# Expert stages written out tile by tile, with TensorE's read of the expert number moved ahead

### Which function is being tuned?

```python
# first expert layer (top 2)
logits = einsum('btd,ed->bte', x, router_w) + router_b
topk_val, topk_idx = top_k(logits, 2)
weights = softmax(topk_val)
h = einsum('btd,efd->btef', x, fc1_w) + fc1_b
h1, h2 = split(h, 2)
y = einsum('bteh,edh->bted', silu(h1) * h2, fc2_w) + fc2_b
out = einsum('bted,bte->btd', y, cw)          # cw: the two weights, zero elsewhere

# second expert layer (top 1)
probs = softmax(t @ gate_W + gate_b)
idx, gw = argmax(probs), max(probs)
hid = gelu(einsum('nd,edf->enf', t, W1) + b1)
out = (einsum('enf,efd->end', hid, W2) + b2)[expert idx] * gw
```

### What was edited?

The engine loop in `tiles` goes: every tile is now emitted as code of its own for TensorE, ScalarE and VectorE, in both stages, with wait values and list addresses that are constants. In TensorE's `emit` the read of the expert number of tile t into a register stands ahead of the turning of tile t+2's rows and of the up products of tile t+1; before, it stood between those and the down products. VectorE's read stays where it was.

```diff
         def tiles(eng, emit, layer, start):
-            N = NE[layer]
-            for t in range(start, RING):
+            for t in range(start, NE[layer]):
                 emit(t, t % RING)
-            with eng.Fori(1, N // RING - 1) as k:
-                for r in range(RING):
-                    emit(RING * k + r, r)
-            for t in range(N - RING, N):
-                emit(t, t % RING)
 
         def within(t, layer):
-            return not isinstance(t, int) or 0 <= t < NE[layer]
+            return 0 <= t < NE[layer]
 
         def ring_count(t, r, base, per):
-            if isinstance(t, int):
-                return per * ((t + base) // RING + 1)
-            return (t - r) * (per // RING) + (per * (base // RING) + per)
+            return per * ((t + base) // RING + 1)
 
         def expert_of(eng, t):
-            return eng.value_load(tile_expert[0:1, bass.ds(t, 1)])
+            return eng.value_load(tile_expert[0:1, t:t + 1])
...
             def emit(t, r):
+                if within(t, layer):
+                    e = expert_of(pe, t)
                 if within(t + 2, layer):
                     turn_rows(t + 2, (r + 2) % RING)
                 if within(t + 1, layer):
                     up(t + 1, (r + 1) % RING)
                 if within(t, layer):
-                    down(t, r, expert_of(pe, t))
+                    down(t, r, e)
```

More of the change, by code:

```diff
@@ L1052, in emit @@
                 per = layer + 1
-                if isinstance(t, int) and 0 <= per * t < E:
+                if 0 <= per * t < E:
                     if t == 0:
@@ L1065, in emit @@
             def emit(t, r):
-                if isinstance(t, int) and t == LIST_AT[layer]:
+                if t == LIST_AT[layer]:
                     last_tiles(dve, layer)
@@ L1082, in emit @@
                     dve.wait_ge(q["down_mm"], t + (base + 1))
-                    if not isinstance(t, int) or t + base >= RING:
+                    if t + base >= RING:
                         dve.wait_ge(tile_out[r], ring_count(t, r, base - RING, 16))
```

### What did one profiled run look like?

How to read it: one execution, slowest core, us unless ns; L and a number is a source line. 1 busy time by engine, 2 the same in 40 slices (tenths; PEclk the granted TensorE clock), 3 DMA queues, 4 the chain that set the end, 5 groups by cost and what they waited for, 6 DMA issues and landing times. The chain is left out here.

```text
span 911.1 us, 22666 instructions
## 1 busy us (share of the span) xinstructions
PE 731.9 (80%) x7296; PEld 539.5 (59%) x7297; DVE 577.8 (63%) x2136; ACT 399.3 (44%) x1063; POOL 385.9 (42%) x405
## 2 busy tenths in 40 slices
PE   4999999964239989955888888888887888459995
PEld 1445545533238878843565666666665666448995
DVE  0157888887626666655777665668887755834443
ACT  0123333333214444524766666666655453024553
POOL 0113688887764555541112111112335444863443
PEclk9999999985559999986999999999998787559998
DMA  9965566200428877733113000000000000457870
GB/s 366 369 244 212 222 235 240 88 25 24 134 66 227 222 210 215 221 87 61 44 30 138 5 2 2 3 3 3 2 3 26 11 26 26 120 147 222 224 226 33
DMA packets 58920, 108.46 MB, mean 119 GB/s; under 512 B 10003, under 2 KB 36035, under 8 KB 55627
## 3 DMA queue, kind: packets, MB, share of 16 engines
q1 hardware_dynamic: 46224, 86.67, 30.6%
q0 software_dynamic: 8064, 15.99, 5.4%
q10 hardware_dynamic: 4539, 4.60, 1.6%
HBM read 89.66 MB, written 17.55 MB: 118 GB/s over the span
## 5 line engine op out<-in xcount | busy, mean ns | idle before, releaser
L449 PE MATMUL ps<-arena,wp 128*128 128x512 f32 (+1 forms) x304 | 144.5, 617 | 12.7 <-DMA wp<-in_wp 12.7
L320 POOL TENSOR_SCALAR spread<-mv 104x5 f32<-104x5 f32 x40 | 13.9, 346 | 275.5 <-DVE mv L307 275.1
L999 PE MATMUL ps<-arena 128*128 128x128 f32 x896 | 126.3, 286 | 0.4 <-issue 0.4
L1007 PE MATMUL ps<-down_w,arena 128*128 x608 | 99.6, 299 | 29.8 <-DVE arena L1076 15.2
L999 PEld LDWEIGHTS ps<-arena 128*128 128x128 f32 x896 | 115.0, 201 | 1.9 <-issue 0.9
L1007 PEld LDWEIGHTS ps<-down_w,arena 128*128 128x128 f32 x608 | 80.2, 198 | 40.8 <-issue 38.3
L449 PEld LDWEIGHTS ps<-arena,wp 128*128 128x128 f32 (+1 forms) x304 | 56.1, 196 | 77.1 <-issue 72.1
L977 POOL DMA_INDIRECT results<-arena,row_of x72 | 69.6, 967 | 66.4 <-DVE arena L1092 63.0
L828 POOL DMA_INDIRECT slots<-rowbuf,slot x80 | 84.9, 1061 | 29.2 <-issue 22.2
L1043 ACT ACTIVATE arena<-ps,arena 128x128 f32<-128x128 f32 x144 | 45.0, 363 | 64.5 <-PE ps L999 28.0
L1397 ACT ACTIVATE arena<-ps,key_bias,frame 128x260 f32<-128x260 f32 x128 | 62.3, 568 | 13.7 <-PE ps L1252 13.6
(11 more groups left out here) (211 smaller groups left out, 1466.0 us busy)
## 6 DMA issues: line engine op xcount, KB each, us to landing
arena<-in_xa SPq DMA_DIRECT2D x24, 1536.0 KB, 9.5
arena<-in_up SPq DMA_DIRECT2D x112, 258.0 KB
arena<-slots SPq DMA_DIRECT2D x40, 129.0 KB
arena<-slots SPq DMA_DIRECT2D x72, 65.0 KB
arena<-results SPq DMA_DIRECT2D x16, 260.0 KB
down_w<-in_down SPq DMA_DIRECT2D x1, 2048.0 KB
slots<-rowbuf,slot POOLq DMA_INDIRECT x80
wp<-in_wp ACTq DMA_DIRECT2D x3, 384.0 KB, 17.5
```

The costliest lines, as they stand in the source:

```text
L449: last = pe.matmul(ps[:, par, :], wp[0:rows_n, c, :], xs[0:rows_n, par, c, :], start=(c == 0), stop=(c == KF))
L999: last = pe.matmul(ps[:, bank + r % 2, at * ET:(at + 1) * ET], up_w[:, r, f * D:(f + 1) * D], rowsT[:, r % 2, :], start=True, stop=True)
L1007: last = pe.matmul(ps[:, 4 + r % 2, 0:D], hid[:, r % 2, c, :], down_w[:, bass.ds(e, 1), c, :].squeeze(1), start=(c == 0), stop=(c == U - 1))
```

### What were the times without the change?

| stretch | what runs | TensorE busy | VectorE busy | granted clock | DMA share, GB/s |
|---|---|---|---|---|---|
| 300 to 320 | first expert stage, loop | 18.89 of 20 | 13.60 of 20 | 1.00 | 0.83, 221 |
| 340 to 360 | first expert stage, loop | 18.86 of 20 | 13.99 of 20 | 1.00 | 0.77, 212 |
| 387 to 401 | its last 8 tiles | 12.45 of 14 | 10.12 of 14 | 1.00 | 0.25, 81 |
| 430 to 460 | attention | 25.79 of 30 | 20.62 of 30 | 1.00 | 0.17, 37 |
| 865 to 880 | second expert stage, loop | 14.95 of 15 | 7.28 of 15 | 1.00 | 0.78, 224 |
| 880 to 896 | its end | 16.00 of 16 | 8.03 of 16 | 1.00 | 0.49, 143 |

### What did the forecast say?

TensorE was taken to set the pace in both expert stages. Gains of 8 to 9 us in the first and about 3 in the second, 11 to 12 us together, come off in full: 899 us, range 892 to 907.

### What happened to the run time?

Change in run time: +1.2%.

The changed kernel takes 920.7 us, the median of 10 runs (912.74 to 923.79), against 909.8 us before (10 runs, 903.37 to 914.77). The ratio is 1.0115, with a 95% interval of 1.0078 to 1.0151: slower by about 10 us, where 899 us was predicted. The profiled execution of the changed kernel took 915.5 us with a span of 913.7 us, so it is one of its quicker ones; the comparison of whole times rests on the medians, and the traces are compared stage by stage.

What follows compares the result with a forecast made beforehand.

Steps and rivals of the forecast that it cites:

- taking the read out of the place between the up and the down products should give part of the other 0.16: First expert stage: moving TensorE's expert-number read ahead gains part of 0.16 us a tile, within 1.79 to about 1.66.
- The 0.16 us itself: First expert stage: gap between the last tiles, 1.72 us each, and two tiles 1.56 us apart; only part was claimed.
- the straight-line code: First expert stage: writing the loop's tiles out gains about 0.08 us a tile, from 1.79 in the loop to 1.72.
- 3 were forecast: Second expert stage: 24 loop tiles gain 0.12 us each, from 2.05 to the straight-line end's 1.93, about 3 us.
- The danger that the prediction named: Both expert stages: fetching longer code beside weight transfers costs 88 tiles 0.2 us net each, about 927 us; slower 0.06.

### Why was the prediction wrong?

**What costs the time is the moved read, and it costs because it now stands behind the down products.** With every tile written out and the read put back between up and down products the kernel took 902.6 us; with it moved ahead, 920.7. In the old loops the same move gave 927.3 us against 909.8. One more read in the new place of the changed kernel, and it was 941.9. So the change is two changes of opposite sign: writing the tiles out gains (909.8 to 902.6; by the ratio 0.9947, about 5 us), and the move loses about 15 us (by the ratios, 1.0115 - 0.9947 = 0.0168 of 909.8).

**The step that failed: "taking the read out of the place between the up and the down products should give part of the other 0.16" us a tile.** It forecast a gain of 0.05 us a tile from the move in the first stage (1.79 to 1.66, of which 0.08 was for the straight-line code), and the move cost 0.13. It took the idle time in front of the down products, labelled "issue", for the read. It is not the read: with the number read at the read's old place but a whole tile earlier, the kernel took 901.7 us, no different from 902.6, and the distance from the last up record to the first down record stayed at 0.36 us. The idle time is the wait for the hidden units, which VectorE's product writes, and 0.39 us of register instructions after it. The 0.16 us itself was no gain to be had: it measured the pace of the last tiles (1.72 us) against one quick tile of 1.56 (381.08 to 382.64), but the next one took 1.89 (to 384.53), and quick and slow tiles still alternate, 1.55 and 1.90, with the read put back in straight-line code. In the kernel before, the read was hidden. These are records of TensorE's sequencer and array from its trace (start in us, length in ns):
```
318.962     up products of a tile start (8 records, the last at 319.744)
318.991 506 TENSOR_LOAD      the read, ended at 319.497
319.785 151 FUSED_REGOPS     L1007, waits for the hidden units
320.174     first down product
```
The read was over 0.25 us before the last up record started, and 0.29 us before the instruction that waits for VectorE began. Over the tiles between 290 and 380 us it ended 0.42 us before the last up record started, on average.

**The cost of the new place was priced at zero.** The prediction asked only what leaves the old place. In the changed kernel the same records read:
```
318.512 151 FUSED_REGOPS     L999, waits for the hidden units
318.900     down products start (4 records, the last at 319.332)
319.123 363 TENSOR_LOAD      the read, ended at 319.486
319.652     the turn of the next rows starts
```
One record follows the next after 0.11 us, so the turn could have started at about 319.44; it started 0.21 us later. The sequencer, which dispatches TensorE's instructions in order, has just stood at the wait for the hidden units and is hardly ahead of the array. Over the tiles between 290 and 380 us the read starts on average 0.22 us before the last down record does, ends 0.11 us after that start, and the turn follows 0.18 us later. With the read put back behind the up products it starts 0.93 us before the last up record does and ends 0.61 us before it.

The Trainium skill, page "Advanced Engine Details and Errata", section "Sequencer and Instruction Queues", says that other engine instructions can be read and queued while the sequencer executes a control instruction. For this read the trace shows otherwise, and the measurement decides: the down products that were already queued went on, but in none of 108 tiles did the turn's weight load, which stands behind the read, start before the read had ended; the closest came 0.13 us after it.

**More products in front of the read do not hide it if they are down products.** In the second stage eight down records stand in front of it, 0.78 us from the first one's start to the last one's, and still it starts only 0.34 us before the last of them (845 to 890 us). The weights of a down product are picked by a register, and ahead of each the sequencer has two instructions of its own. Its records in the changed kernel's second stage (start in us, length in ns):
```
860.094  18 SEQ_ASSERT   L999
860.170  46 FUSED_REGOPS L999
860.294  18 SEQ_ASSERT   L999
860.371  46 FUSED_REGOPS L999
```
That is 0.20 us a product, and the array takes 0.22 for one, so the sequencer gains almost nothing on it. The up products have fixed addresses and no such instructions between them. So the move cost about as much a tile in the second stage as in the first: 4.3 us over 39 tiles or 0.11 a tile (6.1 and 0.16 between repeats of both programs), against 8.9 over 70 or 0.13. The size in the second stage is the less certain: over 24 steady tiles it is 2.01 us against 1.94 with the read put back, but 2.24 against 1.93 in the repeats, where every second tile of the changed program also waited for VectorE's copy of the turned rows. In the first stage the two pairs of traces give 8.9 and 9.0 us.

**Only part of a bare read shows in the total, in the first stage.** The distance from the last down record to the turn grew by 0.17 us on average against the kernel with the read put back (0.112 to 0.283 us between starts, 290 to 380 us of both traces), the one from the turn to the up products by 0.04, and the up products themselves were spread by 0.06 (0.78 to 0.84). The distance in front of the down products shrank by 0.14 (0.357 to 0.219): part of the delay is taken out of the wait for VectorE's product. A tile became 0.13 us longer (134.3 - 125.4 over 70). With two reads there the distance in front of the turn grew by another 0.36 us (0.30 for the read, 0.06 between the two), and the one in front of the down products fell to 0.112, as between any two records; 0.25 us a tile was left of it.

**Straight-line code: the right sign, and in the first stage too high a price.** The forecast took 0.08 us a tile from the last five tiles, plus a share for the read. Written out with the read in its old place, the first stage gained 2.9 us over 70 tiles, 0.04 a tile; the second gained 4.6 us (3.3 in a repeat), where 3 were forecast. Of the 4.6, 2.5 lie in the first 12 tiles, where TensorE waits for rows and where executions of one program differ by 1.6 to 2.2 us; the next 20 tiles gained 2.3 (41.14 to 38.88 us). Two wraps of the loop fall into these, each about 0.4 us, which leaves about 0.07 us a tile; it fits the register instructions that the loop has and the straight line has not, but was not separated from anything else. In the first stage 19 of the 56 tiles of the loop already took only 1.55 to 1.64 us. TensorE's timeline of the kernel before shows one wrap:
```profile
849.66 1.15 PE L1007 MATMUL ps<-down_w,arena 128*128 x8
...
851.66 1.13 PE L1007 MATMUL ps<-down_w,arena 128*128 x8
852.86 0.33 PE L990 MATMUL ps<-ident,arena 128*128 128x128 f32 x1
853.07 1.15 PE L999 MATMUL ps<-arena 128*128 128x128 f32 x8
854.05 1.17 PE L1007 MATMUL ps<-down_w,arena 128*128 x8
```
Across the wrap a tile takes 2.39 us (851.66 to 854.05) and beside it 2.00. The prediction also counted one tile too many between its two marks: 55 tiles in 100.37 us are 1.82 us a tile, not 1.79.

**The danger that the prediction named was not the one that came.** It feared the fetching of longer code. The instruction queue q8 moved 63 packets instead of 54, and the kernel with just that code and the read in its old place is faster than before. (The loops also held 80 tiles, 56 and 24, not 88.)

**What is not settled.** The two traces account for 5.7 us of the difference to the kernel before (6.0 in the first stage, -0.3 in the second), and a repeat of the changed kernel for 9.1 (6.3 and 2.8); the medians differ by 10.9, and the 95% interval of the ratio is 7.1 to 13.7 us. The second stage is the weak term: its start and its steady pace both differ between executions of one program. The rest lies within the scatter of the stretch between the stages, which ranged over 16 us between two runs of one program, with granted clocks of 0.88 and 0.82. Whether the move also has a share there was not separated.

### What carries over to other kernels?

A register read on TensorE's queue costs what the products dispatched ahead of it do not cover. What counts is how far the sequencer is ahead of the array when it comes to the read, not how many products stand before it. Here it was 0.93 us ahead behind up products with fixed addresses, and 0.22 to 0.34 us behind down products whose address is in a register. So place such a read behind the longest run of products with fixed addresses, and not right behind an instruction that waits for another engine. How early the value is there is a different matter and was worth nothing here. Idle time labelled "issue" in front of an instruction can be the register instruction that carries its wait and the arithmetic behind it, so before moving something away from it, check in the trace whether that something had long ended, and price the new place as well as the old one.

### What did the runs show that was not expected?

A read of one number took 0.30 us on TensorE's queue and as much on VectorE's (medians 304 and 305 ns; the rows give shortest, median and longest), from the changed kernel, 272 to 400 us:
```profile
L920 PEldq TENSOR_LOAD <-tile_expert x67: 295/304/503, 272.1 to 398.9; - x67
L920 DVEq TENSOR_LOAD <-tile_expert x67: 299/305/321, 273.1 to 399.7; - x67
```
The Trainium skill, page "DMA: Bandwidth & Descriptors", section "Latency and other measured facts", gives about 600 ns as the floor of a `tensor_load`. The shortest of these took 295 ns; for a number that lies in on-chip memory, as here, the measurement decides.

Two executions of one program differed by 16.6 us (899.1 and 915.7), almost all of it in the attention stretch and with a lower granted clock there, while its first expert stage repeated within 0.3 us. The two profiled spans show this change as costing only 2.6 us (911.1 to 913.7); the length of the first stage and the medians told more.
